# Attention logits as differences to the first key's: 608 columns in place of 640

## What was changed

The keys are replaced by their differences to the first key of their batch and direction, so a head and direction has 19 columns in place of 20; the constants and the expansion of the edge biases lose the same columns. The softmax's first logit is the minimum of the edge bias and the cap of the first key alone (`base0`), copied into the first column of each head and direction once a group (`first_keys`). The mask of a tile is made by two operations, one for each half. In each group the copy stands ahead of the mask of the even tile.

```diff
+NK = NG - 1
+DK = ND * NK
+HK = H * DK
+HALFK = HK // 2
...
+        keys_sb = sb("keys_sb", [P, ND * KC, B, NG])
+        base0 = sb("base0", [P, 2, TPG, ND])
...
                     for a, m in ((sh, t_hi), (sh, t_lo), (sl, t_hi)):
                         for h in range(2):
-                            mm(lgP[:, h, 0:HALF], a[:, c, ns], m[:, b, c, h * HALF:(h + 1) * HALF],
+                            mm(lgP[:, h, 0:HALFK], a[:, c, ns], m[:, b, c, h * HALFK:(h + 1) * HALFK],
                                c == 0 and a is sh and m is t_hi, False)
...
                 for h in range(2):
-                    last = mm(lgP[:, h, 0:HALF], vbT[0:VK, k, :], rep[0:VK, b, h * HALF:(h + 1) * HALF], False, True)
+                    last = mm(lgP[:, h, 0:HALFK], vbT[0:VK, k, :], rep[0:VK, b, h * HALFK:(h + 1) * HALFK], False, True)
...
                 nc.vector.tensor_tensor(cap[:, n % 2, :, :], negvb[:, :, :], allow[:, :, :], ALU.add)\
                     .then_inc(cap_ready, 1)
+                dve.wait_ge(cap_ready, n + 1)
+                nc.vector.tensor_tensor(base0[:, n % 2, :, :],
+                                        vb[:, :, :].rearrange("p t (d m) -> p t d m", m=NG)[:, :, :, 0],
+                                        cap[:, n % 2, :, :].rearrange("p t (d m) -> p t d m", m=NG)[:, :, :, 0],
+                                        ALU.min).then_inc(base0_ready, 1)
+
+            def first_keys(g):
+
+                n = 2 * g // TPG
+                dve.wait_ge(base0_ready, n + 1)
+                free(dve, w_ready, g)
+                s = 2 * g % TPG
+                nc.vector.tensor_copy(
+                    both.rearrange("p (k e d m) -> p k e d m", k=2, d=ND, m=NG)[:, :, :, :, 0],
+                    base0[:, n % 2, s:s + 2, :].unsqueeze(2).to_broadcast([P, 2, H, ND])).then_inc(base_set, 1)
...
-                nc.vector.tensor_tensor(
-                    logit[t % 2].rearrange("p (a h n) -> p a h n", a=2, n=DM),
-                    lgP[:, :, 0:HALF].rearrange("p a (h n) -> p a h n", n=DM),
-                    cap[:, n % 2, t % TPG, :].unsqueeze(1).unsqueeze(1).to_broadcast([P, 2, H // 2, DM]),
-                    ALU.min).then_inc(masked, 1)
+                for h in range(2):
+                    last = nc.vector.tensor_tensor(
+                        logit[t % 2][:, h * HALF:(h + 1) * HALF].rearrange("p (a d m) -> p a d m", d=ND, m=NG)[:, :, :, 1:NG],
+                        lgP[:, h, 0:HALFK].rearrange("p (a d m) -> p a d m", d=ND, m=NK),
+                        cap[:, n % 2, t % TPG, :].rearrange("p (d m) -> p d m", m=NG)[:, :, 1:NG].unsqueeze(1)
+                        .to_broadcast([P, H // 2, ND, NK]), ALU.min)
+                last.then_inc(masked, 1)
...
+            nc.vector.scalar_tensor_tensor(keys_sb[:, :, :, :].rearrange("p c b m -> p c (b m)"), kP, SCALE,
+                                           bk_s[:, :].unsqueeze(2).to_broadcast([P, ND * KC, N20]),
+                                           ALU.mult, ALU.add).then_inc(keys_set, 1)
+            dve.wait_ge(keys_set, 1)
             for h in range(HC):
                 r = slice(h * DH, (h + 1) * DH)
-                nc.vector.scalar_tensor_tensor(keyblk[r, :, h, :, :].rearrange("p c b m -> p c (b m)"), kP[r], SCALE,
-                                               bk_s[r, :].unsqueeze(2).to_broadcast([DH, ND * KC, N20]),
-                                               ALU.mult, ALU.add).then_inc(key_ready, 1)
+                nc.vector.tensor_tensor(keyblk[r, :, h, :, :], keys_sb[r, :, :, 1:NG],
+                                        keys_sb[r, :, :, 0:1].to_broadcast([DH, ND * KC, B, NK]),
+                                        ALU.subtract).then_inc(key_ready, 1)
...
             for g in range(NSG):
                 n = g // 2 + 1
                 more = n < NGR
+                first_keys(g)
                 mask(2 * g)
```

More of the change, by code:

```diff
@@ L67, in build @@
         w1_lo = sb("w1_lo", [P, KC, F], F32R)
-        t_hi = sb("t_hi", [P, B, KC, HM], F32R)
-        t_lo = sb("t_lo", [P, B, KC, HM], F32R)
-        rep = sb("rep", [P, B, HM], F32R)
+        t_hi = sb("t_hi", [P, B, KC, HK], F32R)
+        t_lo = sb("t_lo", [P, B, KC, HK], F32R)
+        rep = sb("rep", [P, B, HK], F32R)
         vt = sb("vt", [P, B, NBLK * DH])
@@ L138, in build @@
         bk_s = sb("bk_s", [P, ND * KC])
-        keyblk = sb("keyblk", [P, ND * KC, HC, B, NG])
+        keyblk = sb("keyblk", [P, ND * KC, HC, B, NK])
         nsel = sb("nsel", [P, 2])
-        rep_f = sb("rep_f", [P, HM])
+        rep_f = sb("rep_f", [P, HK])
+        keys_sb = sb("keys_sb", [P, ND * KC, B, NG])
+        base0 = sb("base0", [P, 2, TPG, ND])
         rows_a = sb("rows_a", [2 * NV, ND, F])
@@ L172, in build @@
         k_done, key_ready, crow_done, crow_ready = sem("k_done"), sem("key_ready"), sem("crow_done"), sem("crow_ready")
+        keys_set, base0_ready, base_set = sem("keys_set"), sem("base0_ready"), sem("base_set")
         fold_done, fold_hi, fold_lo = sem("fold_done"), sem("fold_hi"), sem("fold_lo")
@@ L360, in consts @@
                 free(pe, gc_ready, 2 * b + e - 1)
-                o = trP[0:VK, e, 0:HALF]
+                o = trP[0:VK, e, 0:HALFK]
                 for c in range(KC):
                     for m in (t_hi, t_lo):
-                        mm(o, cst2[:, c, b, :], m[:, b, c, e * HALF:(e + 1) * HALF], c == 0 and m is t_hi, False)
+                        mm(o, cst2[:, c, b, :], m[:, b, c, e * HALFK:(e + 1) * HALFK], c == 0 and m is t_hi, False)
                 for r in range(2):
                     for d in range(ND):
-                        last = mm(o.rearrange("p (h r n) -> p h r n", h=HC, r=2)[:, :, r, d * NG:(d + 1) * NG],
+                        last = mm(o.rearrange("p (h r n) -> p h r n", h=HC, r=2)[:, :, r, d * NK:(d + 1) * NK],
                                   bq_st[:, d * KC + 2 * r + e, :], keyblk[:, d * KC + 2 * r + e, :, b, :],
@@ L447, in _ @@
                 for d in range(ND):
-                    o = foldP[n % 4][:, 0:HC * B * DM].rearrange("p (h b n) -> p h b n", h=HC, b=B)
-                    last = mm(o[:, :, :, d * NG:(d + 1) * NG], wq_raw[:, d, c, ic * P:(ic + 1) * P],
+                    o = foldP[n % 4][:, 0:HC * B * DK].rearrange("p (h b n) -> p h b n", h=HC, b=B)
+                    last = mm(o[:, :, :, d * NK:(d + 1) * NK], wq_raw[:, d, c, ic * P:(ic + 1) * P],
                               keyblk[:, d * KC + c, :, :, :], d == 0, d == 1)
@@ L558, in consts_hi @@
                 free(act, gc_ready, 2 * b + e - 1)
-                nc.scalar.activation(rep_f[CR:VK, e * HALF:(e + 1) * HALF].bitcast(F32R), trP[CR:VK, e, 0:HALF],
+                nc.scalar.activation(rep_f[CR:VK, e * HALFK:(e + 1) * HALFK].bitcast(F32R), trP[CR:VK, e, 0:HALFK],
                                      ACT.Copy).then_inc(gc_hi, 1)
@@ L592, in _ @@
                 nc.scalar.activation(o[:, :, c % 2, :, c // 2, :],
-                                     foldP[n % 4][:, 0:HC * B * DM].rearrange("p (h b n) -> p b h n", h=HC, b=B),
+                                     foldP[n % 4][:, 0:HC * B * DK].rearrange("p (h b n) -> p b h n", h=HC, b=B),
                                      ACT.Copy).then_inc(fold_hi, 1)
@@ L649, in edge_bias @@
                         free(dve, vb_used, 2 * n)
+                        free(dve, base0_ready, n)
                         nc.vector.tensor_scalar(vb[:, :, :], adj_l[0], w_bias[0], cols_sb[:, C_BB:C_BB + 1],
@@ L708, in shift @@
             def shift(n, first, end):
+                dve.wait_ge(base_set, min(n, NSG))
                 dve.wait_ge(masked, (n - 1) * 2 + 2 if n <= NSG - 1 else NT - 2 + end)
@@ L844, in _ @@
                           [:, :, c % 2, :, c // 2, :] for t in (t_lo, t_hi))
-                nc.vector.tensor_tensor(lo, foldP[n % 4][:, 0:HC * B * DM].rearrange("p (h b n) -> p b h n", h=HC, b=B),
+                nc.vector.tensor_tensor(lo, foldP[n % 4][:, 0:HC * B * DK].rearrange("p (h b n) -> p b h n", h=HC, b=B),
                                         hi.bitcast(F32), ALU.subtract).then_inc(fold_lo, 1)
@@ L859, in consts_lo @@
                 dve.wait_ge(gc_hi, 2 * b + e + 1)
-                nc.vector.scalar_tensor_tensor(rep[CR:VK, b, e * HALF:(e + 1) * HALF],
-                                               rep_f[CR:VK, e * HALF:(e + 1) * HALF], nsel[CR:VK, 1:2],
-                                               trP[CR:VK, e, 0:HALF], ALU.mult, ALU.add).then_inc(gc_ready, 1)
+                nc.vector.scalar_tensor_tensor(rep[CR:VK, b, e * HALFK:(e + 1) * HALFK],
+                                               rep_f[CR:VK, e * HALFK:(e + 1) * HALFK], nsel[CR:VK, 1:2],
+                                               trP[CR:VK, e, 0:HALFK], ALU.mult, ALU.add).then_inc(gc_ready, 1)
             consts_lo(0, 0)
@@ L948, in _ @@
             nc.gpsimd.memset(rep_f[:, :], 0.0).then_inc(rep_step, 1)
+            rep_rows = rep_f[:, :].rearrange("p (e d m) -> p e d m", d=ND, m=NK)
```

(5 more changed lines are left out.)

## The program it belongs to

```python
self_feat = vcq @ W_self.T + b_self
output = self_feat
for d in range(2):
    A = adj_f if d == 0 else jnp.swapaxes(adj_f, 1, 2)
    A = A[:, :, :NONGT, :]
    cond = A.sum(-1)
    vb = A @ w_bias + b_bias
    # inside _gat_attention:
    kv = self_feat[:, :ng]
    qh = (self_feat @ Wq.T + bq).reshape(B, N, H, dh)
    kh = (kv @ Wk.T + bk).reshape(B, ng, H, dh)
    aff = jnp.einsum('bnhd,bmhd->bnhm', qh, kh) * (1.0 / np.sqrt(dh))
    mask = cond > 0
    aff = jnp.where(mask[:, :, None, :], aff, NEG) + vb[:, :, None, :]
    w = jax.nn.softmax(aff, axis=-1)
    ...
return v + relu(output)
```

## Baseline

| | before |
|---|---|
| median of 3 runs | 327.67 us |
| profiled execution | 326.81 us |
| its span | 325.0 us |
| mean granted TensorE clock | 0.986 |
| PE busy | 312.6 us (96%) |
| DVE busy | 250.1 us (77%) |
| ACT busy | 139.3 us (43%) |
| from 78 to 295 us: PE, DVE busy | 216.47, 170.25 of 217.00 us |
| from 31 to 47 us (folds): PE, DVE busy | 16.00, 14.04 of 16.00 us |
| chain that ended last | PE 90%, DVE 5%, DMA 2% |

### Its profile

The page is one execution under the profiler, slowest core; times in us unless marked ns, Lnnn a source line. Parts: engine busy times, 40 slices in busy tenths (PEclk is TensorE's granted clock), DMA queues, the critical chain, the costliest instruction groups (busy, mean ns, idle before and its releaser), DMA issues.

```text
span 325.0 us, 6450 instructions
## 1 busy us (share of the span) xinstructions
PE 312.6 (96%) x2618; PEld 282.4 (87%) x2618; DVE 250.1 (77%) x408; ACT 139.3 (43%) x251; POOL 77.7 (24%) x74
## 2 busy tenths in 40 slices
PE   8999999999999999999999999999999999999944
PEld 4878979689999999999999999898989898989932
DVE  6975995978688787888688868786979597938781
ACT  4751832453526252616261626262625344443321
POOL 3038000312053203420253024402431151202000
PEclk9999999999999999999999999999999999999995
DMA  7998062027050525043413523160408050301011
GB/s 238 398 399 318 3 223 96 3 72 279 27 196 2 221 87 185 12 148 160 130 67 103 204 80 118 61 246 31 165 2 305 0 197 3 129 2 67 0 65 67
DMA packets 15552, 41.47 MB, mean 128 GB/s; under 512 B 1921, under 2 KB 2209, under 8 KB 15522
## 3 DMA queue, kind: packets, MB, share of 16 engines
q1 hardware_dynamic: 15522, 41.05, 35.1%
HBM read 32.48 MB, written 8.39 MB: 126 GB/s over the span
## 4 chain that ended last, share of the span: by engine, by line
PE 90%; DVE 5%; DMA 2%; issue 1%; ACT 1%; SPq 1%; DVEq 0%
PE lgP L273 42%; PE sP L273 33%; PE trP L340 9%; PE trP L273 4%; DMA xT<-in_xT 2%; PE trP L329 1%; DVE den L729 1%; DVE mx L712 1%; DVE area_c L748 1%; DVE keyblk L835 1%; SPq L204 1%; DVE area_a L699 0%; DVE sl L690 0%; ACT xh L513 0%; DVE area_a L714 0%
## 5 line engine op out<-in xcount | busy, mean ns | idle before, releaser
L273 PE MATMUL lgP<-t_hi,sh 128*128 128x320 f32 x256 | 65.6, 338 | 0.8 <-DVE sl L690 0.2
L273 PE MATMUL sP<-xh,w_hi 128*128 128x256 f32 x256 | 62.7, 283 | 0.3 <-ACT xh L513 0.3
L273 PE MATMUL sP<-xh,w_lo 128*128 128x256 f32 x256 | 62.6, 283 | 0.0
L273 PE MATMUL lgP<-t_hi,sl 128*128 128x320 f32 x256 | 58.3, 309 | 0.0
L273 PE MATMUL lgP<-t_lo,sh 128*128 128x320 f32 x256 | 58.1, 308 | 0.0
L528 ACT ACTIVATE sh<-sP 128x512 fp32r<-128x512 f32 x32 | 18.9, 597 | 87.7 <-PE sP L273 85.7
L536 ACT ACTIVATE area_c<-trP 106x512 f32<-106x512 f32 x64 | 36.4, 595 | 46.0 <-PE trP L340 46.0
L273 PEld LDWEIGHTS lgP<-t_hi,sh 128*128 128x128 f32 x256 | 40.1, 189 | 11.7 <-issue 7.0
L273 PEld LDWEIGHTS sP<-xh,w_hi 128*128 128x128 f32 x256 | 48.8, 191 | 0.9 <-ACT xh L513 0.8
L273 PEld LDWEIGHTS sP<-xh,w_lo 128*128 128x128 f32 x256 | 48.8, 191 | 0.1
L273 PEld LDWEIGHTS lgP<-t_lo,sh 128*128 128x128 f32 x256 | 42.7, 188 | 0.0
(11 more groups left out here) (129 smaller groups left out, 442.6 us busy)
## 6 DMA issues: line engine op xcount, KB each, us to landing
out<-area_c SPq DMA_DIRECT2D x32, 256.0 KB, 2.3
adj_sb<-in_adj SPq DMA_DIRECT2D x8, 880.0 KB, 6.2
xT<-in_xT SPq DMA_DIRECT2D x11, 512.0 KB, 4.0
xn<-in_xn SPq DMA_DIRECT2D x8, 512.0 KB, 6.9
area_b<-in_xn SPq DMA_DIRECT2D x8, 512.0 KB, 4.7
area_b<-in_xT SPq DMA_DIRECT2D x5, 512.0 KB, 4.6
area_c<-in_wkT SPq DMA_DIRECT2D x8, 256.0 KB, 6.8
area_b<-in_wq SPq DMA_DIRECT2D x8, 256.0 KB, 8.7
```

The lines of the kernel that those rows point to most:

```text
L273: return nc.tensor.matmul(o, a, b, start=start, stop=stop, skip_group_check=True)
```

## Timing with the edit

Change in run time: -0.64%.

The changed kernel takes 325.81 us, the median of 10 executions (324.45 to 327.06), against 327.46 us before (327.02 to 330.11, 10 executions beside it). The ratio is 0.9936, with a 95% interval of 0.9907 to 0.9966: faster by 0.6%, about 2.1 us (the two medians differ by 1.65 us). The profiled execution took 325.39 us and its span is 322.6 us, 2.4 us less than before.

What follows compares the result with a forecast made beforehand. TensorE was taken to bound the loop over sixteen groups. The sum was 5.7 - 1.2 - 0.7 - 0.6 - 0.3 = 2.9 us, rounded up to 3, giving 324.6 us, between 322.8 and 327.4 us.

Steps and rivals of the forecast that it cites:

- The gain of 6.9 ns a matmul: Loop's logit matmuls on TensorE: 16 columns fewer in each of 832 save 6.9 ns each, 0.36 us a group, 5.7 us in all.
- The even mask in two operations: Even tile's mask in each group: a second fixed part, 0.90 us against 0.82, gives back 0.08 us, 1.2 us in all.
- The copy of the first logits: VectorE before the even mask: about 0.2 us long, of which about 0.05 us a group comes through, 0.7 us in all.
- The strongest way to the other side: First-logit copy in each group: runs of two elements make it 0.6 us, not 0.2; 6 us more, kernel near 330.5 us.
- The wait for the copy of weights: TensorE before the value matmuls: the 0.19 us wait grows by 0.04 us, 0.6 us in all.
- The key differences: Ahead of the folds: they add 0.5 us, while the folds get 0.3 us shorter.

## Looking back

### Why the prediction was right in its time, and where its terms missed

**The main cause.** The kernel is faster because TensorE, which bounds the loop, streams 304 columns in place of 320 in each logit matmul. With the columns alone narrowed, masks in one operation and no work for the first logit or the key differences, a group of two tiles takes 16.52 us in place of 16.88, and the kernel 321.55 us, a ratio of 0.9836 (0.9775 to 0.9896). The full change reaches 16.67 us and 325.81 us, a ratio of 0.9936. So more than half of the gain is given back: in the loop (0.15 us a group, 2.2 us in all), ahead of it (1.1 us, as from the turning of the keys to the first fold it takes 5.15 us for 4.02), and by about 1 us that neither of these shows (the clock, below, may be part of it).

**The time and the direction** were right: 324.6 us with 322.8 to 327.4 was forecast and 325.81 us measured, faster by 0.6%; to a change within 1% it gave 0.49. That the terms add up near the measured gain is in good part luck, as the next paragraphs show.

**The gain of 6.9 ns a matmul, 0.36 us a group,** was right. It was read from two widths in the trace of before, and the columns alone showed 0.36 us. (That kernel's mask is 0.03 us shorter as well, so the agreement is not as exact as it looks.)

**The even mask in two operations, 0.08 us a group and 1.2 us in all,** was of the right kind and too large. Cutting the mask of the kernel before costs 0.065 us there, and 1.4 us in the whole kernel. But the forecast was made against the old mask, and the new pair is only 0.03 us longer than that (0.86 for 0.825), as it has 32 elements fewer; from the even tile's last pair to the next logits it takes 1.39 us for 1.38, so about 0.01 us a group came through. The 0.90 us forecast for the pair does not follow from the two operations of 512 elements in 1.29 us either: in proportion that gives 0.77 us, and the fixed part on top was not worked out. The Trainium skill's page "VectorE: DVE Perf Modes" (section "The TRN2 errata") gives an fp32 tensor_tensor add as (N + 151) / 0.96 ns. By it an estimate is 824 for 640, 791 for 608 and 474 for 304 elements, and the traces agree: 825, 791 and 470. The second of a pair starts before the first ends, so the pair takes 0.86 us and not 0.94.

**The copy of the first logits, 0.7 us,** missed. Its length was right (0.2 us forecast, 0.23 measured), but it ends as the even mask can begin; with the copy alone moved out of the way nothing changed (16.66 us a group). By the prediction's own figures hardly any of it should have come through, as 0.51 us of idle time less 0.3 leaves 0.2. What the first logit does cost in the loop is elsewhere: the maximum now waits for two things, and starts 0.10 us after the mask in place of 0.03, which is worth 0.03 us a group. The strongest way to the other side, a copy of 0.6 us because of its runs of two elements, did not come: its 64 elements took 0.23 us, the 32 of the flag operation 0.20.

**The wait for the copy of weights, 0.6 us,** missed: from the odd tile's first logit to the values it takes 3.59 us for 3.71, all that the narrower matmuls give, and the wait is 0.18 us for 0.19.

**The term that was missing** is the wait for the second low part of the self features. It is made by VectorE at the end of a chain from the odd mask. Before, it was ready 0.08 us before TensorE asked for it. The change makes TensorE come earlier, by what the narrower matmuls ahead of it give, and the chain end 0.08 us later, and TensorE now waits about 0.11 us in each group, 1.6 us in all. The prediction looked at the longer odd mask only for VectorE's slack before the even mask. With one operation for the odd tile's mask and two for the even one's, the way from odd to even tile fell from 9.71 to 9.65 us; with nothing for the first logit either, to 9.64. The sum of the loop came out near (3.2 us forecast, 3.42 measured) by luck: the even mask, the copy and the weights' wait, 0.17 us a group of which some 0.02 came, stood in for this one of 0.11.

**The key differences, 0.5 us with 0.3 us back,** were too small. From the turning of the keys to the first fold it takes 5.15 us for 4.09. Half of that 1.06 us is the added operation (0.5 us). The other half is that three of the four operations behind it take 0.65 to 0.68 us, and not 0.48, while GpSimd adds up the adjacency. Their inputs both lie in SBUF; with one input in PSUM they took 0.47 us beside the same GpSimd work. That they disturb each other is what the Trainium skill's page "SBUF — State Buffer" (section "Who interferes with whom") states: a VectorE instruction with two SBUF inputs contends with a GpSimd instruction that reads SBUF. The trace agrees (the fourth one, beside a memset, took 0.472 us). Both sides were slowed, VectorE's operations by about 0.2 us and GpSimd's by 0.11 us (0.64 for 0.52). The folds and constants gave back 0.56 us, more than forecast, and the net is 0.50 us for 0.2.

**What the forecast had no term for** is the clock. TensorE's longer wait for the key differences (1.8 us for 0.8) can be followed by a stretch at 1.2 GHz, seen in one trace, where the folds took 1.7 us more. Five of the changed kernel's ten executions had a mean clock of 0.980 to 0.982 and a median of 326.7 us, the others 325.0 us; with the wait filled with matmuls that nobody reads, none of six had such a clock and the median was 325.05 us. Over all kernels run, 16 of 44 executions with the wait of 1.8 us had such a clock, and 4 of 59 where it was 0.8 us or less, or filled with matmuls that nobody reads. That this is what keeps the gain of the median at 1.65 us, when the trace shows 2.4 us, is likely and not shown. Also open is why the keys are turned between 26.7 and 28.1 us in the seven traces with 608 columns: the two with 640 have 26.8.

### What to carry to other kernels

When the engine that bounds a loop gets faster, list everything it waits for in one round with the slack of each, from the starts in the timeline; a producer that was ready 0.08 us early is a wait as soon as both sides move. An operation cut in two has a price at each place on the path: lay operands out so that one operation can take both halves, even across two PSUM banks. Work put where its engine idles is free, but a further semaphore is not where an operation must also wait for the one just before it: there the maximum began 0.07 us later.

### What the runs showed of the hardware

- An operation of VectorE that waits for the operation just before it and for a second semaphore of its own engine, one long since set, started 0.10 us after the end of the operation before it; with the one wait it was 0.03 us (six kernels with it; three without it, the kernel before among them). That is 0.07 us for a wait that never holds. It came only where the other wait was for the operation just before: in the same kernels the odd mask, which waits for three semaphores that earlier work has set, began without idle time. The trace has a wait instruction of its own between mask and maximum; why it costs this much is not shown.
- Two VectorE operations of 304 elements back to back take 0.86 us, one of 608 elements that reads across the border of two PSUM banks 0.79 us.
- fp32 VectorE operations with two SBUF inputs took 0.65 to 0.70 us in place of 0.47 while GpSimd read SBUF, and GpSimd's took 0.64 us in place of 0.52; beside GpSimd's memset they took 0.47.
- A wait of TensorE of 1.84 us was followed, 0.8 us after it had begun again, by some 3.4 us at 1.2 GHz in one trace; the four other traces with a wait of 1.8 to 1.9 us stayed at 2.4 GHz there. The Trainium skill's page "TensorE: Matmul & The Clock Gate" (section "What's actually happening") says that the gate follows how busy the engine has been recently. The one trace agrees; why the other four kept 2.4 GHz no run here shows.
